# Eight steps of 256 samples in place of four of 512, with nine looked-up tables and a regrouped gram stage

**Profile.** How to read it: one execution, slowest core, us unless ns; L and a number is a source line. 1 busy time by engine, 2 the same in 40 slices (tenths; PEclk the granted TensorE clock), 3 DMA queues, 4 the chain that set the end, 5 groups by cost and what they waited for, 6 DMA issues and landing times.

```text
span 417.7 us, 12166 instructions
## 1 busy us (share of the span) xinstructions
PE 342.1 (82%) x5392; PEld 260.6 (62%) x5392; DVE 227.6 (54%) x579; ACT 182.4 (44%) x221; POOL 276.7 (66%) x297
## 2 busy tenths in 40 slices
PE   1657598776869999986869999996879996987995
PEld 0435375554657778765657778775658784775763
DVE  4996489246588464147695465146796550333300
ACT  2175264532174455533164455533264575343231
POOL 7777777777777777777777777777767777700000
PEclk9998697999899999999969999998999998899999
DMA  7754523122222122222222221322212122200000
GB/s 189 182 137 107 210 52 105 51 55 59 55 54 58 50 53 56 75 60 56 56 57 51 52 56 50 82 56 54 60 48 56 51 52 57 55 17 5 2 0 1
DMA packets 11739, 26.93 MB, mean 64 GB/s; under 512 B 5176, under 2 KB 5304, under 8 KB 11552
## 3 DMA queue, kind: packets, MB, share of 16 engines
q0 software_dynamic: 9216, 18.89, 17.7%
q1 hardware_dynamic: 2472, 7.27, 6.4%
HBM read 26.14 MB, written 0.01 MB: 63 GB/s over the span
## 4 chain that ended last, share of the span: by engine, by line
PE 58%; POOL 22%; issue 13%; ACT 5%; DMA 2%; ACTq 0%
POOL rows L228 22%; PE sum_bank L447 19%; PE vec_bank L473 12%; PE work_bank L499 9%; PE work_bank L509 6%; PE vec_bank L463 5%; PE work_bank L495 3%; ACT vecT L323 3%; PE work_bank L517 2%; PE id_bank L433 1%; DMA rows<-in_tbl,ids_all 1%; PE work_bank L487 1%; DMA ids_all<-in_ids 1%; ACT vecT L312 1%; ACT late L349 1%
## 5 line engine op out<-in xcount | busy, mean ns | idle before, releaser
L228 POOL DMA_INDIRECT rows<-in_tbl,ids_all x288 | 274.0, 951 | 89.1 <-issue 86.2
L260 DVE TENSOR_TENSOR onehot<-id_bank,row_f 125x1024 fp32r<-125x1024 f32 x128 | 150.2, 1216 | 58.6 <-PE sum_bank L447 29.3
L447 PE MATMUL sum_bank<-onehot,parts 125*128 125x512 f32 x512 | 156.1, 439 | 11.6 <-ACT vecT L317 5.4
L447 PEld LDWEIGHTS sum_bank<-onehot,parts 125*128 125x128 f32 x512 | 96.2, 201 | 38.9 <-issue 15.1
L323 ACT COPY vecT<-vec_bank 128x512 f32<-128x512 f32 x72 | 84.2, 1201 | 66.7 <-PE vec_bank L463 66.2
L271 DVE STREAM_TRANSPOSE late<-late 128x832 f32<-128x832 f32 x16 | 28.7, 1791 | 98.3 <-ACT late L332 98.3
L473 PE MATMUL vec_bank<-vecT 128*26 128x26 f32 x4096 | 53.6, 194 | 23.3 <-issue 13.7
L463 PE MATMUL vec_bank<-ident,rows 128*128 128x128 f32 x288 | 47.1, 294 | 27.0 <-DMA rows<-in_tbl,ids_all 22.6
L473 PEld LDWEIGHTS vec_bank<-vecT 128*26 128x26 f32 x4096 | 44.8, 106 | 38.4 <-issue 23.0
L463 PEld LDWEIGHTS vec_bank<-ident,rows 128*128 128x128 f32 x288 | 37.9, 152 | 39.8 <-DMA rows<-in_tbl,ids_all 26.3
L349 ACT ACTIVATE late<-work_bank,w_all 128x256 f32<-128x256 f32 x48 | 22.8, 475 | 57.9 <-PE work_bank L499 38.6
(11 more groups left out here) (23 smaller groups left out, 69.3 us busy)
## 6 DMA issues: line engine op xcount, KB each, us to landing
rows<-in_tbl,ids_all POOLq DMA_INDIRECT x288
late<-in_tbl SPq DMA_DIRECT2D x8, 480.0 KB
w_all<-in_weights SPq DMA_DIRECT2D x1, 1540.0 KB
xT<-in_dense_t SPq DMA_DIRECT2D x4, 256.0 KB, 3.3
late<-in_weights SPq DMA_DIRECT2D x1, 256.0 KB, 2.7
ids_all<-in_ids SPq DMA_DIRECT2D x1, 208.0 KB, 3.1
late<-in_tbl SPq DMA_DIRECT2D x8, 20.0 KB
vecT<-in_ids_t SPq DMA_DIRECT2D x1, 64.0 KB
```

The source lines that it names most:

```text
L228: nc.gpsimd.indirect_dma_start(rows[:, g % ROWS_RING, n, t, :], None, tables[f], bass.IndirectOffsetOnAxis(ids_all[:, TD * d + t, f:f + 1], 0)
L260: nc.vector.tensor_tensor(onehot[:, use % RING, :, :], bass.AP(got.tensor, got.offset, [got.ap[0], [0, PW], [1, QS]]), bass.AP(numbers.ten ...
L447: last = nc.tensor.matmul(sum_bank[into % 2][:], parts[:, part, CH_AT[n] + c0 + c, :], onehot[:, use % RING, c, :], start=(p % PER == 0 an ...
```

**Old kernel.**

- time, median of 3 runs: 421.93 us (419.46 to 423.04)
- profiled execution: time, span: 419.55 us, 417.7 us
- granted TensorE clock, mean of the span: 0.949
- busy: TensorE matmul, weight load: 342.1 us (82%), 260.6 us (62%)
- busy: VectorE, ScalarE, GpSimd: 227.6 us (54%), 182.4 us (44%), 276.7 us (66%)
- chain that ended last: PE 58%, POOL 22%, issue 13%, ACT 5%, DMA 2%

**Reference program.**

```python
e = jnp.stack([tbl_0[ids[:, 0]], ..., tbl_25[ids[:, 25]]], axis=1)      # 2048 x 26 x 128
sd = jnp.einsum('bfd,bd->bf', sparse_values, dense_features)
ss = jnp.einsum('bfd,bgd->bfg', sparse_values, sparse_values)
iu, ju = jnp.triu_indices(F, k=1)
z = jnp.concatenate([dense_features, sd, ss[:, iu, ju]], axis=1)
h = jnp.concatenate([z, r_dense_features], axis=1)                        # 607
h = jnp.maximum(h @ W_top1 + b_top1, 0.0)                                 # 512
h = jnp.maximum(h @ W_top2 + b_top2, 0.0)                                 # 256
y = h @ W_top3
```

**Modification.** The batch goes in eight steps of 256 samples. Table 22 (1000 rows) joins the looked-up ones: nine tables, 17 gathered ones in nine groups (the last of one table). A pack has four chunks of 256 samples in place of two of 512; the ring has six packs and the gram of a step takes four of the next step's 18. `rows` has a buffer for each group of a step. Each of the four gram halves of a step is followed by a layer-1 block of the step behind and a pack of the next; layers 2 and 3 run one step later still. Ids of two tables are spread by one fp32r matmul against a column of the identity. The pairs are compacted with 9 copies of up to three rows in place of 26 of one, into 378 places (some with zero weights). y is stored in four parts.

```diff
-ONEHOT = [4, 6, 7, 9, 10, 15, 17, 19]
+ONEHOT = [4, 6, 7, 9, 10, 15, 17, 19, 22]
...
-KT = 3
-KP = PAIRS // KT
+KT, KP = 3, 126
...
+def pair_blocks():
+    blocks, at = [], 0
+    for c0, n in [(0, 2)] + [(c, 3) for c in range(2, VECS - 1, 3)]:
+        width = max(c0 + n, 3)
+        blocks.append((c0, n, width, at))
+        at += n * width
...
-    PER = 4
+    PER = 2
     PACKS = PER * NH
     PW = CH_MAX // PER
-    RING = 2 * PER
-    AHEAD = 8
+    TWO = 2
+    PAIRED = PER * TWO
+    RING = 6
+    AHEAD = 4
...
+    ROWS_AT_FIRST = {1: 0, 3: 1, 5: 2, 7: 3, 9: 4, 11: 5, 13: 6, 15: 7, 17: 8}
+    ROWS_AFTER = {4: 1, 5: 2, 7: 3, 9: 4, 11: 5, 13: 6, 15: 7, 17: 8}
+    TURN_AFTER = {RING - 1: 0, RING + 1: 1}
+    PAIRS_AFTER = {6: 0, 10: 1}
+    X_AFTER = 8
...
-        rows = sb("rows", [P, ROWS_RING, FG, TD, DIM])
+        rows = sb("rows", [P, GROUPS, FG, TD, DIM])
...
-                for c in range(GC):
-                    last = nc.vector.tensor_copy(pairs[:, tile % 2, pairs_of(c, c + 1)], turned[:, c, 0:c + 1])
+                for c0, n, width, m0 in pair_blocks():
+                    last = nc.vector.tensor_copy(
+                        pairs[:, t, m0:m0 + n * width].rearrange("p (c i) -> p c i", i=width),
+                        turned[:, c0:c0 + n, 0:width])
...
-                for c in range(PW):
+                for c in range(width):
                     for part in range(PARTS):
-                        last = nc.tensor.matmul(sum_bank[into % 2][:],
+                        last = nc.tensor.matmul(sum_bank[into % 2][:, 0:DS],
                                                 parts[:, part, CH_AT[n] + c0 + c, :], onehot[:, use % RING, c, :],
...
+            def table_step(d, p):
+                if (PACKS * d + p) % PAIRED == PAIRED - 1:
+                    spread_ids((NH * d + p // PER) // TWO + 2)
+                lookup(d, p)
...
+            for d in range(STEPS):
+                if d == 1:
                     pe.wait_ge(w1x_summed, 1)
                 for p in range(PACKS):
...
+                    if d and p == AHEAD - 1:
+                        if d >= 2:
+                            layer2(d - 2, 0)
+                            layer2(d - 2, 1)
+                        transpose_rows(d, 0)
+                        if d >= 2:
+                            layer3(d - 2)
+                    if d == 0 or p >= AHEAD:
+                        table_step(d, p)
+                    rows_after = ROWS_AFTER if d else ROWS_AT_FIRST
+                    if p in rows_after:
+                        transpose_rows(d, rows_after[p])
+                    if d and p in PAIRS_AFTER:
+                        transpose_pairs(d - 1, PAIRS_AFTER[p])
+                pe.wait_ge(sum_drained, NH * (d + 1))
+                pe.wait_ge(x_copied, d + 1)
+                pe.wait_ge(vec_drained, rows_at(d, GROUPS - 1) + 1)
+                for t in range(TD):
                     for h in range(2):
-                        gram(q, t, h)
...
+                        gram(d, t, h)
+                        if d:
+                            layer1(d - 1, 2 * t + h)
+                        if d + 1 < STEPS:
+                            table_step(d + 1, 2 * t + h)
+            for d in range(STEPS - 2, STEPS):
+                if d == STEPS - 1:
+                    transpose_pairs(d, 0)
+                    transpose_pairs(d, 1)
+                    for m in range(M1):
+                        layer1(d, m)
+                for m in range(M2):
+                    layer2(d, m)
+                layer3(d)
```

More of the change, by code:

```diff
@@ L9 @@
 HID1, HID2 = 512, 256
-ONEHOT = [4, 6, 7, 9, 10, 15, 17, 19]
+ONEHOT = [4, 6, 7, 9, 10, 15, 17, 19, 22]
 VECS = FEATS + 1
 PAIRS = VECS * (VECS - 1) // 2
-KT = 3
-KP = PAIRS // KT
+KT, KP = 3, 126
 TILES = 16
 P = 128
+def pair_blocks():
[4 more added lines that the diff above has]
+        at += n * width
+    assert at == KT * KP
+    return blocks
 def build(nc, dense_t, ids, ids_t, tables, weights, y):
-    fp32, fp32r, fp16, i32 = (mybir.dt.float32, mybir.dt.float32r, mybir.dt.float16, mybir.dt.int32)
+    fp32, fp32r, i32 = mybir.dt.float32, mybir.dt.float32r, mybir.dt.int32
     ALU, ACT = mybir.AluOpType, mybir.ActivationFunctionType
-    TD, TQ = 2, 4
-    DUOS, QUADS = TILES // TD, TILES // TQ
-    DS, QS = TD * P, TQ * P
+    TD = 2
+    STEPS = TILES // TD
+    DS = TD * P
     RP = 125
@@ L31, in build @@
     CH_MAX = max(CH)
-    assert all(tables[f].shape[0] == RP * c for f, c in zip(ONEHOT, CH)) and NG % 2 == 0
-    PER = 4
+    assert all(tables[f].shape[0] == RP * c and c % 2 == 0 for f, c in zip(ONEHOT, CH))
+    PER = 2
     PACKS = PER * NH
     PW = CH_MAX // PER
-    assert all(c == CH_MAX for c in CH)
-    RING = 2 * PER
-    AHEAD = 8
+    TWO = 2
+    PAIRED = PER * TWO
+    RING = 6
+    AHEAD = 4
     RAWS, HIGHS = 3, 2
@@ L42, in build @@
     FG = 2
[L43 to L44 removed]
+    GROUPS = (NG + FG - 1) // FG
     M1, M2 = HID1 // P, HID2 // P
@@ L55, in build, with rows_at, gram_at, group @@
     NW = W3 + 1
[L57 to L78, removed]
+    ROWS_AT_FIRST = {1: 0, 3: 1, 5: 2, 7: 3, 9: 4, 11: 5, 13: 6, 15: 7, 17: 8}
[3 more added lines that the diff above has]
+    X_AFTER = 8
+    VEC_USES = GROUPS + 2 * TD
+    def rows_at(d, j):
+        return VEC_USES * d + j
+    def gram_at(d, t, h):
+        return VEC_USES * d + GROUPS + 2 * t + h
     def place(v):
         return VECS - 1 - v
-    def pairs_of(c, n):
-        end = PAD + PAIRS - c * (c + 1) // 2
-        return slice(end - 1, end - 1 - n if end > n else None, -1)
+    def group(j):
+        return GATHERED[FG * j:FG * (j + 1)]
     ids_v = ids.rearrange("(p t) f -> p t f", t=TILES)
@@ L100, in build @@
         ids_all = sb("ids_all", [P, TILES, FEATS], i32)
-        rows = sb("rows", [P, ROWS_RING, FG, TD, DIM])
-        xT = sb("xT", [P, 2, QS])
-        vecT = sb("vecT", [P, QS, VECS])
+        rows = sb("rows", [P, GROUPS, FG, TD, DIM])
+        xT = sb("xT", [P, 2, DS])
+        vecT = sb("vecT", [P, DS, VECS])
         parts = sb("parts", [RP, PARTS, sum(CH), DIM], fp32r)
[L105 to L112, removed]
+        onehot = sb("onehot", [RP, RING, PW, DS], fp32r)
+        idsT = sb("idsT", [STEPS * NH // TWO, TWO * DS], fp32r)
+        ids_i = vecT[0:STEPS * NH // TWO, :, :].rearrange("k s v -> k (s v)")[:, 0:TWO * DS].bitcast(i32)
+        lines = sb("lines", [97, 2 * DS])
+        y_quad = [lines[32 * q:32 * q + 1, :] for q in range(STEPS // 2)]
+        pick = sb("pick", [STEPS * NH // TWO, STEPS * NH // TWO], fp32r)
         ident = sb("ident", [P, P])
-        late_len = max(2 * (PAD + PAIRS) + KT * DS + 3 * BL * GC + (M1 + M2) * DS, (RAWS + HIGHS) * CH_MAX * DIM)
+        heights = sorted(set(CH))
+        row_i = {c: sb(f"row_i{c}", [RP, c], i32) for c in heights}
+        row_f = {c: sb(f"row_f{c}", [RP, c]) for c in heights}
+        late_len = max(2 * KT * KP + KT * DS + 3 * BL * GC + (M1 + M2) * DS, (RAWS + HIGHS) * CH_MAX * DIM)
         late = sb("late", [P, late_len])
@@ L153, in build @@
         weights_loaded, w1x2_loaded = sem("weights_loaded"), sem("w1x2_loaded")
-        gathered = [sem(f"gathered{n}") for n in range(ROWS_RING)]
-        ones_set, ident_set, pick_set = sem("ones_set"), sem("ident_set"), sem("pick_set")
+        gathered = [sem(f"gathered{n}") for n in range(GROUPS)]
+        ident_zero, ident_set, pick_set = sem("ident_zero"), sem("ident_set"), sem("pick_set")
         rows_numbered, row_f_set = sem("rows_numbered"), sem("row_f_set")
@@ L198, in _ @@
             sp.dma_start(w1x2, weights[:, 0:HID1]).then_inc(w1x2_loaded, 16)
[L199 to L205, removed]
+            for d in range(2, STEPS):
+                load_x(d)
@@ L207, in _ @@
+            for q in range(STEPS // 2):
+                sp.wait_ge(work_drained, NW * 2 * (q + 1))
+                sp.dma_start(y.rearrange("(p q t) o -> q p (t o)", p=P, q=STEPS // 2)[q:q + 1],
+                             y_quad[q].rearrange("o (p t) -> o p t", p=P)).then_inc(y_stored, 16)
+            sp.wait_ge(y_stored, 16 * (STEPS // 2))
         @block.gpsimd
         def _(pool):
-            nc.gpsimd.memset(ident[:], 0.0).then_inc(ones_set, 1)
-            nc.gpsimd.memset(pick[:], 0.0).then_inc(ones_set, 1)
@@ L211, in _ @@
-            nc.gpsimd.iota(row_i[:], pattern=[[1, CH_MAX]], base=0, channel_multiplier=CH_MAX
-                           ).then_inc(rows_numbered, 1)
-            pool.wait_ge(ones_set, 2)
+            nc.gpsimd.memset(ident[:], 0.0).then_inc(ident_zero, 1)
+            for c in heights:
+                nc.gpsimd.iota(row_i[c][:], pattern=[[1, c]], base=0, channel_multiplier=c
+                               ).then_inc(rows_numbered, 1)
+            pool.wait_ge(ident_zero, 1)
             nc.gpsimd.affine_select(out=ident[:], in_=ident[:], compare_op=ALU.not_equal, fill=1.0, base=0,
@@ L215, in _ @@
```

(177 more changed lines are left out.)

155 lines of the change are left out of this document (22 added, 133 removed).

**Estimate beforehand.** The prediction took gathers and TensorE as even at 43 us a step; a floor of 383 us behind the gathers (343 + 5 + 11 + 24) plus 7 x 1.5 us of stalls gave about 394 us, range 382 to 414.

**Outcome.** Change in run time: -3.5%.

The changed kernel takes 407.53 us (median of 10 runs, 405.3 to 408.73) against 422.14 us of the kernel before in the same comparison: ratio 0.9653, 95% interval 0.9627 to 0.9678, 14.6 us less. The profiled execution took 407.42 us, its span is 405.5 us.

What follows compares the result with a forecast made beforehand.

Steps and rivals of the forecast that it cites:

- The pace of the gathers: GpSimd: 1.26 us a gather as before, so 272 gathers end at 343 us, 20 us earlier.
- a floor of 383 us: Whole kernel: last gather at 343 us, then 5 landing to copies, 11 gram halves, 24 last two MLPs.
- TensorE's layers, 6.5 us a step: TensorE, each step: layers take about 6.5 us, with a layer-1 block at 0.78 us.
- 43 against 43, even: Each step: TensorE's work of 43 us equals 34 gathers at 1.26 us, 43 us.
- the tail: Behind the last gather: four gram halves, each with a layer-1 block, take about 11 us.
- the 18 packs: TensorE, each step: 144 lookups of 256 columns at 0.14 us take 20 us.
- the row transposes: TensorE, each step: row transposes at 0.11 us each take 3.7 us.
- the spreads and pair transposes: TensorE, each step: the rest of the work, some 3 us.
- The four gram halves: TensorE, each step: gram with its stalls takes 9.6 us, from 76.9 us over 32 halves before.
- 1.5 us of stalls: Each step: mutual stalls of evenly loaded TensorE and gathers add 1.5 us, counted for seven steps.
- The rival: TensorE lookups: weight load sets 0.19 us each, a step grows 7 us to 50, time 435 us; chance of slower 0.12.

Runs made afterwards that it cites:

- the high part alone: The changed kernel with the lookups of the low part left out, half of the lookup matmuls; 389.5 us, ratio 0.9242.

**Why the prediction was right, and where a step of it was off.**

The forecast was 394 us with a range of 382 to 414; measured were 407.53 us, 14.6 us less than before. Direction and range held; the gain was half of what was forecast, and that the time fell in the range was in part luck, as the terms below show.

**The main cause of the outcome.** TensorE waits less, and that outweighs what it has more to do: in the traces its idle time fell from 75.6 to 49.4 us while its busy time grew from 342.1 to 356.1 us. The largest part is the pauses within the gram stage. With only a pack between two gram halves TensorE stops in the middle of a half; with a layer-1 block and a pack, in the changed kernel, it does not: the idle time in the gram put down to "issue" fell from 13.7 to 2.9 us. With the layer-1 blocks of steps 2 to 6 moved back among the packs, and everything else as changed, the kernel took 416.55 us in place of 407.53: 9.0 us of the 14.6 are this regrouping. The clock does not explain them, as from the second gram on it was granted at 0.99 in both traces, with TensorE busy for 290.9 us in both. With the ninth table gathered again the kernel took 410.54 us, so that table, with 16 gathers fewer and 16 packs more, is worth 3.0 us net; they lie ahead of the second gram, which started at 100.50 us in place of 97.27. The two were tried one at a time. Their sum, 12 us, leaves some 2.6 us; whether these come from the smaller steps, or from the granted clock, whose mean over the span rose from 0.949 to 0.979, was not tried and stays open.

**The pace of the gathers was right, their place on the path was not.** The prediction let the 272 gathers end at 343 us and built a floor of 383 us behind them. They ended at 346.9 us, and with half of the lookups left out the kernel waited 36.0 us for gathered rows and took 389.5 us, so there is such a floor, some 6 us higher than said. But the changed kernel does not run on it: the last gram starts 21 us after the last gather, and it waits for TensorE's work.

**The step that failed: TensorE's layers, 6.5 us a step.** The prediction took a layer-1 block for 0.78 us, half of the 1.55 us that two and six records took in the timeline of the kernel before. Those eight records are one block of 256 samples: each of its four fp32 products shows as two records (the three products of line 472, in 8 steps of four blocks, are 96, and the page of the changed kernel shows 192 records). A block took 1.65 us in the changed kernel. In the step from 279.04 to 323.88 us the four blocks took 6.9 us, layer 2 took 3.45 and layer 3 0.95, together 11.3: 4.8 us more than forecast. Of these, 3.8 are the layer-1 blocks (6.9 against 4 x 0.78); how layers 2 and 3 entered the 6.5 the prediction does not say. Against that the gram cost less, as below; what is left of the difference turned "43 against 43, even" into TensorE, at 45.1 us a step, above the gathers by about two microseconds. The same error stands in the tail: the last four gram halves with their blocks took 13.9 us and not 11.

**The other terms.** In the same step the 18 packs took 19.2 us (forecast 20), or 0.133 us a lookup with its gaps, the row transposes 3.6 (3.7), the spreads and pair transposes 2.5 (3). The four gram halves were put too dear: 9.6 us with the pauses of the kernel before, measured 7.0 and one wait of 1.24 us for ScalarE. The prediction carried the old pauses over, and so missed the very thing that the regrouping removes, 1.4 us a step. The measured terms sum to 44.8 us. The forecast of 43 with 1.5 us of stalls, 44.5, came near it, but by two errors against each other, and the time was then summed from the gathers' end, 383 us and 1.5 a step, and not strung from TensorE's own steps: 97.3 us up to the second gram, six steps of 45.1 and 37.5 us from the last gram to the end give the span of 405.5.

**The rival.** The way to slower was a lookup paced by its weight load at 0.19 us (the record of one took 201 ns in the kernel before). That did not come: the mean weight load record is 196 ns, but a pair of packs, 16 lookups, goes by in 1.99 us, 0.12 us a lookup, so the length of a weight load's record is not its pace.

**What to carry to other kernels.**

When many tiny matmuls follow each other, look whether the engine pauses in mid-group with "issue" as the cause, and try putting longer matmuls that you have anyway between the groups; here a layer-1 block of 8 records and 1.65 us between halves of 128 matmuls was, alone, worth 9 us. Before adding up an engine's work, count how many records one product leaves, and take paces from start to start. An experiment that moves work can fill idle time elsewhere: with the layer-1 blocks of steps 1 to 6 moved the kernel lost 4.3 us, as those of step 1 filled waits for gathered rows; with those of step 1 left in place and steps 2 to 6 moved, it lost the full 9.0.

**What the runs showed of the hardware.**

**TensorE's pauses stand about 128 matmuls apart.** With only a pack between gram halves (the layer-1 blocks of steps 2 to 6 moved back), TensorE paused, within a gram stage, after each 127 or 128 recorded matmuls, and as each has a weight load, after about 256 instructions. In these grams 3.3 to 4.0 us passed from one resumption to the next (247.24, 251.24 and 255.08 us in one step). Of the 32 such intervals, within a gram stage or right behind it, in this trace, that of the changed kernel and that with the blocks of steps 1 to 6 moved, 12 were 3.45 or 3.46 us and one was shorter (3.27). In the changed kernel the instruction queue moved 47 packets, 0.77 MB in all or 16 KB each, and TensorE's 2 x 6020 matmuls and weight loads make 47.0 blocks of 256; before, 2 x 5392 make 42.1, and the page shows 42 packets; with eight looked-up tables 2 x 5904 make 46.1, with 46 packets, and with the high part alone 2 x 5444 make 42.5, with 43. That TensorE waits for the next block of instructions is inferred from these counts; no run changed the supply itself. The distance of the pauses agrees with them. Within the gram stages the pauses were 0.2 to 1.3 us each in the run with the blocks of steps 2 to 6 moved back, while between 100 and 340 us that run shows none put down to issue outside the gram. In the changed kernel, with the layer-1 block and the pack in between, half to half is 4.6 us (279.04 to 283.63), longer than the 3.3 to 4.0, and the pauses are gone. With the block alone, in the last gram, the halves follow after about 3.6 us, and pauses of 0.23 to 0.36 us are in them.

**Half the columns, half the time.** A lookup of 256 columns took 0.12 us start to start, one of 512 columns 0.24; the busy time of all lookups went from 156.1 us in the page before to 175.4, which is the ninth table's share (156.1 x 9/8 = 175.6).
